# Two stacked residual layers on one core: the last two images share one second layer, and five smaller moves

**Trace summary.** How to read it: one execution, slowest core, us unless ns; L and a number is a source line. 1 busy time by engine, 2 the same in 40 slices (tenths; PEclk the granted TensorE clock), 3 DMA queues, 4 the chain that set the end, 5 groups by cost and what they waited for, 6 DMA issues and landing times.

```text
span 1717.7 us, 28795 instructions
## 1 busy us (share of the span) xinstructions
PE 1600.2 (93%) x7646; PEld 968.1 (56%) x7646; DVE 1472.4 (86%) x4749; ACT 1433.2 (83%) x2954; POOL 1402.3 (82%) x1747
## 2 busy tenths in 40 slices
PE   1799999998989999999898999999989899999896
PEld 1576676675226767766323767667622576676421
DVE  6699999886988999988797999998879788888497
ACT  0699999998759999989775999999877799999575
POOL 0699999897668999988676999989857799999476
PEclk9899999999999999999999999999999999999998
DMA  8200000000351000000054000000012100000012
GB/s 312 107 1 1 1 1 1 1 1 1 147 197 50 1 1 2 1 1 1 22 202 169 1 1 1 1 1 1 1 50 100 49 1 1 1 1 1 1 82 115
DMA packets 11341, 70.10 MB, mean 41 GB/s; under 512 B 1456, under 2 KB 2864, under 8 KB 2992
## 3 DMA queue, kind: packets, MB, share of 16 engines
q1 hardware_dynamic: 11184, 68.30, 10.2%
HBM read 34.74 MB, written 33.55 MB: 40 GB/s over the span
## 4 chain that ended last, share of the span: by engine, by line
POOL 26%; ACT 24%; PE 24%; DVE 17%; issue 8%; DMA 0%; SPq 0%; POOLq 0%; DVEq 0%; ACTq 0%
DVE rec L839 9%; POOL kk L592 9%; ACT normed L491 8%; PE bank L277 7%; PE bank L342 7%; POOL rstd L604 6%; ACT kk L503 6%; ACT u L521 5%; ACT s L515 4%; POOL t_odd L627 4%; POOL t_even L627 4%; PE bank L281 3%; PE bank L333 2%; PE bank L331 2%; PE bank L332 2%
## 5 line engine op out<-in xcount | busy, mean ns | idle before, releaser
L592 POOL TENSOR_TENSOR kk<-kk 128x512 f32<-128x512 f32 x512 | 527.2, 1041 | 4.2 <-ACT kk L503 4.2
L342 PE MATMUL bank<-kk,value_t 128*128 128x512 f32 x1024 | 523.9, 611 | 5.3 <-POOL kk L592 4.7
L604 POOL TENSOR_TENSOR rstd<-moment,minus_half 128x4 f32<-128x4 f32 x384 | 394.3, 1027 | 4.2 <-DVE moment L754 3.8
L503 ACT ACTIVATE kk<-bank,bias_kr 128x512 f32<-128x512 f32 x512 | 320.8, 679 | 3.9 <-PE bank L333 3.9
L331 PE MATMUL bank<-z_hi,wkr_hi 128*128 128x512 f32 x640 | 286.6, 448 | 0.0
L333 PE MATMUL bank<-z_lo,wkr_hi 128*128 128x512 f32 x640 | 253.7, 396 | 0.0
L332 PE MATMUL bank<-z_hi,wkr_lo 128*128 128x512 f32 x640 | 253.2, 396 | 0.0
L839 DVE RECIPROCAL rec<-bank 128x512 f32<-128x512 f32 x64 | 214.6, 3354 | 34.8 <-PE bank L277 33.9
L342 PEld LDWEIGHTS bank<-kk,value_t 128*128 128x128 f32 x1024 | 171.1, 188 | 127.5 <-POOL kk L592 97.8
L281 PEld LDWEIGHTS bank<-cst,normed 128*128 128x128 f32 x1024 | 128.6, 142 | 157.8 <-issue 149.4
L491 ACT ACTIVATE normed<-t,shift,rstd 128x128 f32<-128x128 f32 x512 | 211.2, 500 | 0.5 <-POOL shift L608 0.5
(11 more groups left out here) (89 smaller groups left out, 2923.7 us busy)
## 6 DMA issues: line engine op xcount, KB each, us to landing
xs<-x SPq DMA_DIRECT2D x32, 1024.0 KB, 4.6
out<-xs SPq DMA_DIRECT2D x32, 1024.0 KB, 3.9
key_t<-w_key_t SPq DMA_DIRECT2D x1, 256.0 KB, 5.6
value_t<-w_value_t SPq DMA_DIRECT2D x1, 256.0 KB, 4.7
cst<-consts SPq DMA_DIRECT2D x1, 128.0 KB, 6.5
row<-rows SPq DMA_DIRECT2D x1, 128.0 KB, 5.8
qkv_t<-w_qkv_t SPq DMA_DIRECT2D x1, 96.0 KB, 4.9
kk<-w_whiten SPq DMA_DIRECT2D x1, 64.0 KB, 5.6
```

The lines of the kernel that those rows point to most:

```text
L342: mm(bank[5][:, :], value_t[:, piece(j)], kk[:, j * TILE:(j + 1) * TILE], start=(j == 0), stop=(j == HJ - 1)).then_inc(v_done, 1)
L503: f(kk[:, j * TILE:(j + 1) * TILE], bank[3 + j % 2][:, :], ACT.Relu, bias=bias_kr[:, j:j + 1]).then_inc(relu_ready, 1)
L592: tt(k, k, k, ALU.mult).then_inc(k_ready, 1)
L604: tt(rstd[i][:, :], var, minus_half[:, :], ALU.pow).then_inc(rstd_ready[i], 1)
```

**Timings so far.**

| what | value |
| --- | --- |
| time, median of 3 | 1718.77 us |
| time of the profiled execution, its span | 1719.74 us, 1717.7 us |
| TensorE matmul busy | 1600.2 us (93%) |
| VectorE busy | 1472.4 us (86%) |
| ScalarE busy | 1433.2 us (83%) |
| GpSimd busy | 1402.3 us (82%) |
| granted TensorE clock of the run | 0.983 |
| statistics of image 0 end; its group norm ends | 31.6 us; 35.8 us |
| first Silu table load of the chain | 1.23 us at 47.73 us |
| last layer 0 product ends; first reciprocal of the last layer 1 | 1612.05 us; 1627.81 us |

**Reference program.**

```python
# layer 0, for each image; _block is taken for both spatial orders, which agree pixel by pixel
t = gn(x)                                   # group norm, 32 groups of 4 channels, over all pixels
t = ln(t, g0, b0)                           # layer norms over the 128 channels of a pixel
y1 = ln(t, g1, b1)
t = t + silu(y1) @ W_out.T
w = ln(t, g2, b2) @ W_whiten.T
t = t + sigmoid(w @ W_recep.T) * (square(relu(w @ W_key.T)) @ W_value.T)
x = x + 2 * t
# layer 1, for each image; it needs the group norm over the whole image that layer 0 left
n = gn(x)
q, k, v = Wq @ n, Wk @ n, Wv @ n            # 64 x pixels each
num, den = exp(B) @ (exp(k) * v), exp(B) @ exp(k)
x = x + Wm @ (q * (num / den))
```

**Patch.**

- The second layer of image 2 no longer interrupts image 3: images 2 and 3 share one layer 1 of 32 pairs at the end. Scaled weights, biases and gains exist twice for that. The group norm of image 3 is computed at the start of the joined layer.
- For images 0 and 1, part of the step that follows layer 1 (two norms and their statistics, the affine of the next tile, a table load for Silu) is done inside layer 1. The table for Exp is loaded ahead of the wait for the biases.
- In layer 1 the o of a pair is computed behind the reciprocal of the next pair; rec and ratio get two buffers; the last products come one pair later. The den product waits for e alone, not for its swapped copy and the product with v.
- The group norm needs one TensorE product and one aggregation in place of two products and six small operations. The scaling of the layer 1 weights moves from VectorE to ScalarE.
- Image 0 is loaded in 16 pieces, ahead of everything else on its queue; the weights come on the queue of ScalarE, which also prepares them. VectorE takes the statistics tile by tile.

```diff
+FIRST = 16
 LAG = 5
-LAG_1 = 2
+LAG_1 = 3
+LAST = 2
 HEAD = LAG + 3
...
+        def frozen_at(g, t):
+            return TILES <= g < (IMAGES - LAST + 1) * TILES and g % TILES == t
         def starts_layer_1(g):
-            return g >= TILES and g % TILES == HEAD - 1
+            return frozen_at(g, HEAD - 1)
...
+        def run(step, layer_1):
 
             for g in range(ALL + LAG):
                 step(g)
-                if starts_layer_1(g) and g < ALL:
-                    layer_1(g // TILES - 1, g)
-            last_norm()
-            layer_1(IMAGES - 1, ALL + LAG)
-
-        def pair_on(p, lag):
-            return lag <= p < PAIRS + lag
+                if starts_layer_1(g):
+                    layer_1(g // TILES - 1, 1, g)
+            layer_1(IMAGES - LAST, LAST, ALL + LAG)
...
+            def group_norm(b, which):
+                pe.wait_ge(gn_dve, norms_before(b, which) * GN_DVE + 2)
+                one(small[:, 0:FIVE], group_sum, five).then_inc(gn_pe, 1)
...
+                for p in range(pairs + LAG_1):
...
                         pe.wait_ge(qkv_ready, b + 1)
...
+                        wait(pe, relu_ready, g - 3, HJ)
+                    if pair_on(p, 0, pairs):
+                        if p == PAIRS:
+                            pe.wait_ge(qkv_ready, b + 2)
+                        need(swap_ready, p)
                         project(k_bank, 1, p, False).then_inc(kb_done, 1)
                         need(v_ready, p)
                         project(v_bank, 2, p, True).then_inc(vb_done, 1)
-                    if pair_on(p, 1):
+                    if p == 0:
+                        wait(pe, t1_ready, g - 1)
+                        biases(q_bank, b)
+                        if images > 1:
+                            wait(pe, silu_ready, ALL)
+                            group_norm(b + 1, 1)
+                    if pair_on(p, 1, pairs):
...
+                        need(e_ready, p)
+                        need(rec_ready, p - 1)
+                        mix(den_bank, e[(p - 1) % 2], False).then_inc(den_done, 1)
...
                         need(ratio_ready, p - 2)
                         need(ev_ready, p)
-                        mix(den_bank, e[(p - 1) % 2], False).then_inc(den_done, 1)
                         mix(num_bank[(p - 1) % 2], ev_swap, True).then_inc(num_done, 1)
...
+                    if p == 2:
+                        pe.wait_ge(bias_ready, b + 1)
+                        if images > 1:
+                            pe.wait_ge(gn_dve, (norms_before(b + 1, 1) + 1) * GN_DVE)
...
+                    if p < pairs + 1:
+                        if pair_on(p, 3, pairs):
+                            last_product(p - 3)
+                        if pair_on(p, 2, pairs):
+                            query(p - 2)
+                    elif p == pairs + 1:
+                        if more:
+                            need(ratio_ready, PAIRS - 1)
...
+                    else:
+                        if more:
+                            need(swap_ready, PAIRS)
+                            keys(g - 3, 0)
+                            need(v_ready, PAIRS)
+                            keys(g - 3, 1)
+                        last_product(p - 3)
...
+            for dst, src in ((row, rows), (vec, vecs), (whiten, w_whiten), (key_t, w_key_t), (recep_t, w_recep_t),
+                             (bt, b_t), (cst, consts)):
+                weight(dst[:, :], src, early_loaded)
+            for dst, src in ((out_t, w_out_t), (qkv_t, w_qkv_t), (wm_t, w_m_t)):
+                weight(dst[:, :], src, late_loaded)
+            weight(value_t[:, :].rearrange("p (j c) -> p j c", j=HJ), w_value_t.rearrange("(j p) c -> p j c", p=C),
+                   late_loaded)
+            act.wait_ge(early_loaded, EARLY)
+            f(exp_b[:, :], bt[:, :], ACT.Exp).then_inc(setup_act, 1)
+            f(g_row[:, :], row[:, piece(0)], ACT.Copy, scale=2.0).then_inc(setup_act, 1)
...
+            f(warm[:, :], vec[:, 0:1], ACT.Silu).then_inc(setup_act, 1)
...
+                f(warm[:, :], vec[:, 0:1], ACT.Exp)
                 act.wait_ge(bias_ready, b + 1)
...
+                for p in range(pairs + LAG_1):
+                    if pair_on(p, 0, pairs):
+                        bias = bias_qkv[p // PAIRS]
                         need(den_done, p - 1)
+                        need(kb_done, p + 1)
+                        f(e[p % 2][:, :], k_bank[:, :], ACT.Exp, bias=bias[:, 1:2]).then_inc(e_ready, 1)
                         need(ev_ready, p)
-                        need(kb_done, p + 1)
-                        f(e[p % 2][:, :], k_bank[:, :], ACT.Exp, bias=bias_qkv[:, 1:2])
                         for h in range(2):
                             at, half = (slice(i * IC, (i + 1) * IC) for i in (1 - h, h))
-                            last = f(e_swap[at, :], k_bank[half, :], ACT.Exp, bias=bias_qkv[half, 1:2])
-                        last.then_inc(e_ready, 1)
+                            last = f(e_swap[at, :], k_bank[half, :], ACT.Exp, bias=bias[half, 1:2])
+                        last.then_inc(swap_ready, 1)
                         need(vb_done, p + 1)
-                        f(v_swap[:, :], v_bank[:, :], ACT.Identity, bias=bias_qkv[:, 2:3]).then_inc(v_ready, 1)
-                    if pair_on(p, 2):
+                        f(v_swap[:, :], v_bank[:, :], ACT.Identity, bias=bias[:, 2:3]).then_inc(v_ready, 1)
+                    if images > 1 and p == 1:
+                        scale_weights(b + 1)
...
+                    if images == 1 and p == pairs + 1:
...
+                        norm(2, g - 2)
+                    if pair_on(p, 3, pairs):
                         for h in range(2):
-                            need(y_ready, (p - 3) * 2 + h + 1, 2)
-                            need(ob_done, (p - 2) * 2 + h + 1, 2)
+                            need(y_ready, (p - 4) * 2 + h + 1, 2)
+                            need(ob_done, (p - 3) * 2 + h + 1, 2)
                             f(ys[h][:, :], bank[h][:, :], ACT.Copy).then_inc(ys_ready, 1)
...
+                    if images == 1 and p == pairs:
+                        input_affine(g)
+                        f(warm[:, :], vec[:, 0:1], ACT.Silu)
+                        norm(1, g - 1)
...
+                if images == 1:
+                    rsqrt(1, g - 1)
+                    rsqrt(2, g - 2)
+                else:
+                    gain_of(b + 1, 1)
...
+            for t in range(TILES):
+                if t % (TILES // FIRST) == 0:
+                    dve.wait_ge(first_loaded[t * FIRST // TILES], 16)
+                v.bn_stats(gn_in[:, t * 6:(t + 1) * 6], xs[:, t * TILE:(t + 1) * TILE]).then_inc(in_stats, 1)
...
                     v.bn_aggr(gn_mv[:, :], stats[:, :]).then_inc(gn_dve, 1)
+                    done(1)
+                    v.tensor_tensor(four[:, :, 1:3], four[:, :, 0:1].to_broadcast([C, GROUP, 2]),
+                                    gn_mv[:, :].unsqueeze(1).to_broadcast([C, GROUP, 2]), ALU.mult).then_inc(gn_dve, 1)
...
+                    dve.wait_ge(gn_pe, n + 1)
+                    v.bn_aggr(gn_group[:, :], small[:, 0:FIVE]).then_inc(gn_dve, 1)
...
-                for part in range(4):
...
-                moments(1, n2)
                 if not behind_layer_1(g):
+                    moments(1, n2)
                     low(n4)
-                if on(g, 3):
-                    wait(dve, t1_ready, n3 + 1)
-                    halves_of(2, n3, t1)
-                moments(2, n3)
+                    third_norm(n3)
...
-            def layer_1(b, g):
+            def layer_1(b, images, g):
+                pairs = images * PAIRS
 
                 def need(sem_, count, each=1):
                     pair_wait(dve, sem_, b, count, each)
 
-                dve.wait_ge(bias_done, b + 1)
-                v.tensor_copy(bias_qkv[:, 0:3], q_bank[:, 0:3]).then_inc(bias_ready, 1)
-                for p in range(1, PAIRS + 1):
-                    need(den_done, p)
-                    v.reciprocal(rec[:, :], den_bank[:, :]).then_inc(rec_ready, 1)
-                    need(num_done, p)
-                    need(rec_ready, p)
-                    v.tensor_tensor(ratio[:, :], rec[:, :], num_bank[(p - 1) % 2][:, :], ALU.mult).then_inc(ratio_ready, 1)
+                def output(p):
                     need(ob_done, (p - 1) * 2, 2)
                     need(qb_done, p)
                     need(ratio_ready, p)
-                    v.scalar_tensor_tensor(out=o[:, :], in0=q_bank[:, :], scalar=bias_qkv[:, 0:1], in1=ratio[:, :],
-                                           op0=ALU.add, op1=ALU.mult).then_inc(o_ready, 1)
-
-            whole_norm(0, 0)
-            run(step, layer_1, last_norm)
+                    v.scalar_tensor_tensor(out=o[:, :], in0=q_bank[:, :], scalar=bias_qkv[(p - 1) // PAIRS][:, 0:1],
+                                           in1=ratio[p % 2][:, :], op0=ALU.add, op1=ALU.mult).then_inc(o_ready, 1)
+                if images > 1:
```

(188 more changed lines are left out.)

145 lines of the change are left out of this document (65 added, 80 removed).

**After the run.** The kernel now needs 2.5% less time.

The changed kernel takes 1675.39 us (median of 4 runs, 1674.78 to 1676.23) against 1718.76 us before (median of 4). The ratio is 0.9746 with a 95% interval of 0.9729 to 0.9763: 43 us faster. The span of the profiled execution falls from 1717.7 to 1672.9 us, by 44.8 us.

The account below looks back on a forecast made before the run. TensorE was taken to bound the kernel, so only its idle time and slow stretches could be won. Terms of 14, 14, 7, 7 and 5 us sum to 47, kept as 45: 1674 us, 8 times in 10 between 1662 and 1689.

Parts of the forecast that it names:

- layer 1 of image 2 no longer cuts into the steps: Image 2's layer 1 boundary, removed by joining: about 11.5 us idle and an estimated 2.5 us of slow clock, 14 us.
- the two cuts that stay: Layer 1 boundaries of images 0 and 1: shorter waits at exit and entry, 7 us each, 14 us.
- pairs of image 2 fill the time of image 3's group norm: At the end: image 3's norm and a 1.28 us table load stood ahead of all pairs; filling that time gains 7 us.
- shorter pairs, 64 of them: Layer 1 pairs: TensorE's 4.87 us sets the pair instead of 5.0; 0.1 us each, 7 us, partly counted at boundaries.
- start: Image 0's loading: statistics end near 28 instead of 31.6 us; shorter norm and early Silu table add 1 us each: 5 us.
- The exit's waits: Exits of the two remaining layer 1 boundaries: the 3.9 us wait for normed goes, with most of the clock dip.
- the 2.7 us wait: Entry into layer 1: part of it goes, as den skips the swapped copy and the table comes early.
- the shorter norm: At the start: the shorter group norm gives 1 us of the 5 us.
- The early Silu table: At the start: loading the Silu table early gives 1 us of the 5 us.
- The strongest way to the other side: Layer 1 pairs: VectorE-TensorE round trip makes them 5.9 instead of 5.0 us; 64 lose 58 us, ending near 1730 us.

**Why the prediction was right in the sum, and where its terms were not.**

The forecast was 1674 us and the kernel takes 1675.4 us. The main cause of the gain is idle time of TensorE in and around layer 1 that is gone, 34.1 of the 44.8 us by which the span of the profiled execution fell. With the join alone undone the kernel takes 1692.0 us, with the work of the next step put back behind layer 1 it takes 1686.4 us, with o ahead of the next reciprocal 1685.6 us, and with all three undone 1719.2 us, no faster than the kernel before (1718.8 us). What else was changed gave nothing that reached the end without these three.

A cut stands here for a layer 1 between two steps, measured from the t0 of one tile (GpSimd's addition that ends its first norm) to the t0 two tiles on. It has an entry, up to the first reciprocal, 16 pairs, and an exit behind the last reciprocal. The terms, as forecast and as the two traces show them, in us gained:

| term | forecast | measured |
| --- | --- | --- |
| layer 1 of image 2 no longer cuts into the steps | 14 | 17.0 |
| the two cuts that stay | 14 | 8.9 |
| pairs of image 2 fill the time of image 3's group norm | 7 | 5.7 |
| shorter pairs, 64 of them | 7 | 12.5 |
| start | 5 | 4.3 |
| longer drain behind the last reciprocal | not seen | -1.7 |

That the sum fits to 1.4 us is in part luck: the join and the pairs gave 8.5 us more than counted, and the other terms together 8.8 us less.

- The join: before, the third cut took 116.5 us for two steps of 9.73 us and 16 pairs of 5.00 us, so 17.0 us of overhead went with it. With the join alone undone the kind of cost is confirmed: the third cut has 12.6 us of overhead, and the time ahead of the first reciprocal at the end grows by 6.9 us.
- The two cuts that stay: they got 7.3 and 7.8 us shorter, of which 3.1 us each are their 16 shorter pairs; 4.2 and 4.7 us remain, where 7 each were forecast. The exit's waits behaved as forecast: TensorE's longest wait, 3.9 us for normed, went, and the granted clock behind it, which had been 0.50 for 5 us (the lower level, 1.2 GHz), stayed at 1.00. With the next step's work put back both exits are 5.0 us longer. The Trainium skill, page "TensorE: Matmul & The Clock Gate", section "Part 1: The HAM clock gate (the "warmup" mystery)", says that the array is throttled by default and that activity releases it; the trace agrees, as the same products took 0.43 us behind that wait, and 0.23 us later, with TensorE at work and the clock back at 1.00.
- One step that failed in that term is the entry. The forecast let part of the 2.7 us wait go since den no longer waits for the swapped copy and the Exp table comes early. The wait is still 2.4 us, and from the t0 ahead of layer 1 to the first reciprocal it takes 12.3 us against 12.4. The second pair's k projection still waits for the swapped copy of the first (they share a bank), and the den product stands behind that projection in TensorE's order; the biases also come behind the first projections now. So the early den gained nothing at the entry. The slow clock behind this wait is there too: 0.66 over the 5 us from 419 us, a mean of the two levels.
- The other is the price of the late o, which the forecast left out. With o put ahead of the next reciprocal again each exit is 2.1 us shorter (23.3 against 25.5 us). At the end the o of two pairs come behind the last reciprocal, so the drain takes 16.5 in place of 14.8 us. The 12.5 us of the pairs are in part paid back there.
- The time of image 3's group norm: 5.7 us were gained, where 7 were counted. The norm and the table load that the forecast read from the chain come to 5.3 us.
- The pair: the mechanism was right, the size was not. The forecast took TensorE's busy time, 48.74 us for 10 pairs, as its own work, so that 4.87 us would set the pair. The pair takes 4.80 us, TensorE has no gap (50.00 of 50 us), and VectorE waits 0.28 us in each. The two traces show the 0.07 us between: the 24 matmul records of a pair span 4.87 us in both kernels from the first start to the last (modelled) end, but in the changed kernel the next pair's first record starts 0.07 us before that end. In the kernel before, TensorE waited for o there, and this tail counted as busy in each pair. So 0.195 us a pair were gained, where 0.1 us were forecast. The Trainium skill, page "Trainium Kernel Development and Optimization", section "Performance Expectations", calls matmul busy time a bad metric for how close a kernel is to its roofline, since matmuls are pipelined; here it was 0.07 us in 4.87 too long for what TensorE needs, which agrees with that.
- The start: the statistics end at 28.7 us (forecast 28), since they now follow the DMA, which moves 352 GB/s as before, and the shorter norm gives 1.0 us as forecast. The early Silu table, counted with 1 us, shows 0.1 us in the first tiles: the table load of the kernel before lay between t0 of the first tile and of the second, and these come 3.8 and 3.9 us earlier than before. The term was right to 1 us, but five profiles with this start spread over 2.3 us at tile 38, so the gain is known only as 2.1 to 4.4 us.
- The strongest way to the other side, a round trip between VectorE and TensorE in each pair, did not come: in the stretch of pairs TensorE waits for nothing.

The table's terms less the 0.9 us that the steps lost come to 45.8 us. The first pairs of the joined layer lost about 1 us more, which leaves the 44.8 us by which the span fell. From the first reciprocal to the sixteenth they take 73.1 us, where 15 rounds of 4.80 us are 72.1; the granted clock was 0.66 there from 1511 to 1516 us. With the next step's work put back it was 1.00 at the same place, and the 16 pairs took 71.9 us.

**What to carry to other kernels.**

Where a second stage cuts into a pipelined loop, price the cut as its length less its steps and its own steady work: here 17 us each, more than any single wait in it shows, since the entry, the exit and a slow clock behind the longest wait add up. Joining two such stages removes a whole cut; moving the next step's preparation inside shortens the exit alone (by 5.0 us each here), and the entry stays as it was. To learn what an engine needs when nothing holds it up, do not divide its busy time by the number of rounds while it still waits once per round: the modelled tail in front of each wait makes it too long (4.87 in place of 4.80 us here).

**What the runs showed of the hardware that was not expected.**

A wait can cost more than its length. With the next step's work put back behind layer 1, TensorE's wait for normed grew from 0.4 to 4.4 us, by 4.0 us, and both exits by 5.0 us: behind the wait the granted clock fell to the lower level.

Whether the clock falls behind a wait differed between two entries of the same code. In the kernel with the join alone undone TensorE waits 2.4 us for the first swapped copy at the first and at the second entry alike. Behind the first of these waits the granted clock was low, behind the second it was not:

```profile
421.00:426.00 5.00, 4.74 (x18) 1.06 (x20) 0.09 (x1) 3.61 (x6) 2.76 (x5) 0.66 0.01 3
826.00:831.00 5.00, 3.89 (x18) 0.93 (x18) 1.33 (x4) 3.60 (x7) 3.21 (x6) 1.00 0.01 3
```

(us from the span's start, us, busy us of TensorE, its weight load, VectorE, ScalarE and GpSimd with the numbers of their instructions, granted clock, DMA share, GB/s.) The first entry took 12.3 us and the second 10.6 us, so by these two the slow clock cost 1.7 us. With the next step's work put back the entries took 12.8 us (granted clock 0.66 over 5 us) and 11.2 us (1.00). The changed kernel has the slow clock at both of its entries (0.66 over the 5 us from 419 us and from 825 us). What decides whether the clock falls is left open. With all three parts undone the clock was also low directly behind the last reciprocal of the third cut (0.83 over 10 us), where TensorE had last waited 1.35 us; that exit took 30.5 us and the two others 29.0 and 28.9.
